# Two-layer transformer with routed experts: the input kept in six buffers for its residual, expert weights loaded one layer later, and idle TensorE products at the layers' end

**Trace summary.** The page is one execution under the profiler, slowest core; times in us unless marked ns, Lnnn a source line. Parts: engine busy times, 40 slices in busy tenths (PEclk is TensorE's granted clock), DMA queues, the critical chain, the costliest instruction groups (busy, mean ns, idle before and its releaser), DMA issues.

```text
span 601.8 us, 18854 instructions
## 1 busy us (share of the span) xinstructions
PE 537.8 (89%) x6051; PEld 331.1 (55%) x6052; DVE 476.7 (79%) x1352; ACT 419.4 (70%) x974; POOL 407.0 (68%) x899
## 2 busy tenths in 40 slices
PE   6999999999999998889999999999989934999991
PEld 3556666666665654444444444444444424899991
DVE  3777889988888989998898888888888252677772
ACT  2157777777776766678888888888877812887881
POOL 5357878878887987545666666666655651687773
PEclk9999999999999999999999999999999965999997
DMA  4767788898788766555555555556540015233310
GB/s 123 129 125 139 129 137 154 153 181 176 146 161 167 128 126 130 111 101 107 111 117 116 119 118 119 119 120 119 111 83 29 29 44 169 70 88 99 89 56 9
DMA packets 76794, 68.49 MB, mean 114 GB/s; under 512 B 11000, under 2 KB 67871, under 8 KB 76712
## 3 DMA queue, kind: packets, MB, share of 16 engines
q1 hardware_dynamic: 67784, 55.80, 46.6%
q10 hardware_dynamic: 6144, 5.27, 4.5%
q0 software_dynamic: 2784, 6.37, 3.0%
HBM read 44.26 MB, written 22.74 MB: 111 GB/s over the span
## 4 chain that ended last, share of the span: by engine, by line
PE 59%; DVE 13%; DMA 8%; issue 7%; POOL 5%; SPq 3%; ACT 3%; DVEq 0%; POOLq 0%
PE ps_max L533 13%; PE ps_acc L605 12%; DVE negmax L1020 8%; PE ps_max L812 5%; PE ps_x L655 4%; DMA xres<-in_L_attn_x_dram 4%; PE ps_acc L824 4%; PE ps_acc L679 3%; PE ps_mv L626 3%; DVE rest L1033 2%; PE ps_mv L824 2%; PE ps_max L541 2%; PE ps_exp L812 2%; DMA parts_dram<-parts 2%; POOL probs L1357 2%
## 5 line engine op out<-in xcount | busy, mean ns | idle before, releaser
L1020 DVE TENSOR_REDUCE negmax<-ps_max 128x2 f32<-128x512 f32 (+1 forms) x448 | 298.5, 680 | 53.3 <-PE ps_max L541 27.2
L850 ACT ACTIVATE probs<-ps_exp 128x512 f32<-128x512 f32 x448 | 254.3, 594 | 84.6 <-PE ps_exp L572 79.8
L533 PE MATMUL ps_max<-qk_ops 61*128 61x256 bf16 (+1 forms) x1024 | 163.3, 259 | 21.1 <-DVE negmax L1020 14.4
L572 PE MATMUL ps_exp<-qk_ops 64*128 64x256 bf16 (+1 forms) x1024 | 159.3, 260 | 0.9 <-ACT probs L850 0.6
L605 PE MATMUL ps_acc<-probs,v_aug 128*32 128x256 f32 (+1 forms) x2048 | 124.7, 359 | 2.1 <-POOL probs L1357 1.8
L533 PEld LDWEIGHTS ps_max<-qk_ops 61*128 61x128 bf16 x1024 | 60.3, 94 | 101.4 <-issue 46.2
L1357 POOL TENSOR_SCALAR_AFFINE_SELECT probs<-probs 128x256 f32<-128x256 f32 (+1 forms) x192 | 89.6, 482 | 12.3 <-ACT probs L850 10.5
L605 PEld LDWEIGHTS ps_acc<-probs,v_aug 128*32 128x32 f32 x2048 | 52.9, 109 | 49.8 <-issue 16.7
L1382 POOL TENSOR_TENSOR parts<-rest,parts 128x512 bf16<-128x512 f32 x32 | 37.1, 1159 | 40.6 <-ACT parts L898 38.6
L572 PEld LDWEIGHTS ps_exp<-qk_ops 64*128 64x128 bf16 x1024 | 61.2, 94 | 5.5 <-ACT probs L850 4.0
L541 PE MATMUL ps_max<-causal_g,shifted_b 64*128 64x128 bf16 (+1 forms) x384 | 59.3, 233 | 0.0
(11 more groups left out here) (147 smaller groups left out, 935.6 us busy)
## 6 DMA issues: line engine op xcount, KB each, us to landing
parts_dram<-parts SPq DMA_DIRECT2D x32, 384.0 KB, 3.8
qk_ops<-parts_dram SPq DMA_DIRECT2D x64, 192.0 KB
qk_ops<-parts_dram SPq DMA_DIRECT2D x64, 128.0 KB
trow<-rows_dram SPq DMA_DIRECT2D x39, 130.0 KB, 2.1
qk_ops<-parts_dram SPq DMA_DIRECT2D x64, 64.0 KB
x_dram<-yn SPq DMA_DIRECT2D x16, 131.0 KB, 4.5
xin<-x_dram SPq DMA_DIRECT2D x16, 131.0 KB, 2.4
xin<-in_L_attn_x_dram SPq DMA_DIRECT2D x16, 128.0 KB, 2.9
```

The costliest lines, as they stand in the source:

```text
L533: last = nc.tensor.matmul(bank[:, a * nk:(a + 1) * nk], q_ops[at:at + MAX_ROWS, r, h, blk * P:(blk + 1) * P], k_ops[at:at + MAX_ROWS, r, h ...
L572: last = nc.tensor.matmul(bank[:, w * nq:(w + 1) * nq], k_ops[at:end, r, h, kb * P:(kb + 1) * P], q_ops[at:end, r, h, q0:S], start=(w == 0 ...
L850: nc.scalar.activation(probs[:, hf, u], ps_exp[u % 2][:], ACT.Exp, scale=SCALE).then_inc(exp_done, 1)
L1020: nc.vector.tensor_reduce(dst, src, AX.X, ALU.max, negate=True).then_inc(max_reduced, 1)
```

**Starting point.**

| what | value |
|---|---|
| median of 3 runs | 605.05 us (604.26 to 605.95) |
| the profiled execution's own time | 603.84 us |
| its span in the profile | 601.8 us |
| TensorE busy (PE) | 537.8 us, 89% of the span |
| VectorE busy (DVE) | 476.7 us, 79% |
| ScalarE busy (ACT) | 419.4 us, 70% |
| GpSimd busy (POOL) | 407.0 us, 68% |
| DMA | 68.49 MB, mean 114 GB/s |

**Task.**

```python
def attn(x, Wq, Wk, Wv, Wo, bo):             # 16 heads of 8, causal
    q, k, v = split_heads(x @ Wq), split_heads(x @ Wk), split_heads(x @ Wv)
    scores = einsum('bhqd,bhkd->bhqk', q, k) / sqrt(8)
    scores = where(causal, -inf, scores)
    ctx = einsum('bhqk,bhkd->bhqd', softmax(scores), v)
    return merge_heads(ctx) @ Wo + bo

def ffn(x, ...):                             # pre-norm attention, then top-1 of 8 experts
    hn = layernorm(x, ln1_g, ln1_b)
    o = full_attention(hn @ wq + bq, hn @ wk + bk, hn @ wv + bv)   # no mask
    x = x + (o @ wo + bo)
    hn2 = layernorm(x, ln2_g, ln2_b).reshape(-1, 128)
    idx = argmax(hn2 @ gate_w + gate_b)      # one expert for each token
    y = relu(hn2 @ w1[e] + b1[e]) @ w2[e] + b2[e]   # 128 -> 512 -> 128, e = idx
    return x + y

x = layernorm(x + attn(x, ...))
out = layernorm(x + ffn(x, ...))
```

**Change tried.**

`xin` has six buffers in place of two, and the residual of a job is read from there, by the bias's addition and by `make_rows`; the second load and `xres` are gone. The load of an input waits until the job six before has used its buffer for the last time. The 16 expert weight loads are issued by ScalarE in slots 18 to 25 in place of 4 to 11. One store of padding rows moves from behind the plan into slot 20. TensorE gets products whose result nobody reads: 7 behind the last output projection, 7, 3 and 7 in the slot after it, and 32 after the last ranking. In the experts' step, the statistics of the last tile come ahead of the inversion of the tile before it.

```diff
--- before.py
+++ after.py
@@ -48,6 +48,7 @@
 ROWS_G = P // 2
 MASK_AT = 6 * HD
 AHEAD = 4
+INPUTS = 6
 UNITS = (6, 8)
 MAX_TURN = (3, 2)
 V_TURN = (5, 4)
@@ -160,8 +161,7 @@
         b1_in = sb("b1_in", [E * FC, P])
 
 
-        xin = sb("xin", [P, 2, BLK, X1_ROW])
-        xres = sb("xres", [P, 2, BLK, D])
+        xin = sb("xin", [P, INPUTS, BLK, X1_ROW])
         xhat = sb("xhat", [P, BLK, D])
         xT = sb("xT", [P, AHEAD, S])
 
@@ -239,7 +239,6 @@
         experts_in = sem("experts_in")
         biases_in = sem("biases_in")
         xin_in = [sem(f"xin_in{p}") for p in range(2)]
-        xres_in = [sem(f"xres_in{p}") for p in range(2)]
         parts_out = [sem(f"parts_out{p}") for p in range(2)]
         ops_in = [sem(f"ops_in{r}") for r in range(4)]
         mask_in = sem("mask_in")
@@ -351,23 +350,16 @@
                 k, g, p = n + d, i + (par + d) // 2, (par + d) % 2
                 if k >= 2:
                     hold(sp, x_turned, 2 * i + par + d - 1)
+                if k >= INPUTS:
+                    hold(sp, xb_ready, k - INPUTS + 1)
+                    if layer_of(k - INPUTS) == 1:
+                        hold(sp, row_tails, k - INPUTS - B + 1)
                 if layer_of(k) == 0:
-                    src, to = x[2 * g + p], xin[:, p, :, 0:D]
+                    src, to = x[2 * g + p], xin[:, k % INPUTS, :, 0:D]
                 else:
                     hold(sp, x1_out[p], 16 * (g - B // 2 + 1))
-                    src, to = x1_dram[2 * g + p - B], xin[:, p]
+                    src, to = x1_dram[2 * g + p - B], xin[:, k % INPUTS]
                 sp.dma_start(to, src.rearrange("(b p) f -> p b f", p=P)).then_inc(xin_in[p], 16)
-
-            def load_residual(i, par, n):
-                if n >= 2:
-                    hold(sp, y_ready, 2 * i + par - 1)
-                    if layer_of(n - 2) == 1:
-                        hold(sp, row_tails, 2 * i + par - 1 - B)
-                if layer_of(n) == 0:
-                    src = x[2 * i + par]
-                else:
-                    src = x1_dram[2 * i + par - B][:, 0:D]
-                sp.dma_start(xres[:, par], src.rearrange("(b p) f -> p b f", p=P)).then_inc(xres_in[par], 16)
 
             def store_parts(i, par, n, d):
 
@@ -480,8 +472,9 @@
                     load_columns()
                 if n == 3:
                     load_other_consts()
-                if is_job(n):
-                    load_residual(i, par, n)
+                if n == B + 4:
+                    hold(sp, consts_ready, CONST_STEPS)
+                    sp.dma_start(rows_dram[E * REGION:E * REGION + P], pad_rows[:]).then_inc(pads_out, 16)
                 if is_job(n - 2) and layer_of(n - 2) == 0:
                     store_x1(i, par, n)
                 if is_job(n + 1):
@@ -633,7 +626,7 @@
                 job = 2 * i + par + 4
                 if layer_of(k) == 0:
                     pe.wait_ge(xin_in[p], 16 * (i + 3))
-                    src = xin[:, p, :, 0:D]
+                    src = xin[:, k % INPUTS, :, 0:D]
                 else:
                     pe.wait_ge(xhat_ready, job - B + 1)
                     src = xhat
@@ -711,10 +704,10 @@
                                             start=(blk == 0), stop=(blk == BLK - 1), skip_group_check=True)
                 last.then_inc(ranked, 1)
 
-            def keep_busy(times):
+            def keep_busy(times, bank=ps_exp[0]):
 
                 for _ in range(times):
-                    nc.tensor.matmul(ps_exp[0][:], ident_b[:], shifted_b[:, 0:P].unsqueeze(1).to_broadcast([P, 4, P]),
+                    nc.tensor.matmul(bank[:], ident_b[:], shifted_b[:, 0:P].unsqueeze(1).to_broadcast([P, 4, P]),
                                      start=True, stop=True, skip_group_check=True)
 
             pe.wait_ge(consts_ready, IDENT_STEPS)
@@ -761,12 +754,21 @@
                         turn_oo(i, par, n)
                     if u == LATE_O[n <= B] + 1 and hf == 0 and is_job(n - 1):
                         project(i, par, n)
+                        if n == JOBS:
+                            pe.wait_ge(max_reduced, unit_base(JOBS, 1))
+                            keep_busy(7, ps_max[0])
                     if u in (3, 4) and hf == 1 and is_job(n + 4):
                         score_qk(i, par, n, u - 3)
                     if u == 6 and hf == 0 and is_job(n - 2) and layer_of(n - 2) == 1:
                         gate(i, par, n)
                     if u == 0 and hf == 0 and is_job(n - 3) and layer_of(n - 3) == 1:
                         rank(i, par, n)
+                        if n == JOBS + 1:
+                            keep_busy(7, ps_max[0])
+                    if u == 5 and hf == 0 and n == JOBS + 1:
+                        keep_busy(3, ps_max[0])
+                    if u == 6 and hf == 0 and n == JOBS + 1:
+                        keep_busy(7, ps_max[0])
 
             def slot(i, par, n):
                 if n == -2:
@@ -788,6 +790,7 @@
 
             run_slots(slot)
             rank((JOBS + 2) // 2, 0, JOBS + 2)
+            keep_busy(32, ps_max[0])
 
 
             pe.wait_ge(slots_ready, B)
@@ -923,8 +926,8 @@
                 for u in range(8):
                     if is_job(n) and u < UNITS[layer_of(n)]:
                         exp_unit(i, par, n, hf, u)
-                    if u == 4 and hf == 0 and 4 <= n < 4 + E:
-                        load_expert(n - 4)
+                    if u == 4 and hf == 0 and B + 2 <= n < B + 2 + E:
+                        load_expert(n - B - 2)
                     if u == MAX_TURN[n < B] and is_job(n + 1):
                         copy_max(i, par, n, 1, hf)
                     if u == 3 and hf == 0 and is_job(n + 3):
@@ -1328,13 +1331,16 @@
             def expert_step(i, t):
                 if 0 <= t - 1 < TILES:
                     add_t(i, t - 1)
+                if t == TILES:
+                    statistics_t(i, t - 1)
+                    mean_var_t(i, t - 1)
                 if 0 <= t - 2:
                     invert_t(i, t - 2)
-                if 0 <= t - 1 < TILES:
+                if 0 <= t - 1 < TILES - 1:
                     statistics_t(i, t - 1)
                 if 0 <= t - 2:
                     out_t(i, t - 2)
-                if 0 <= t - 1 < TILES:
+                if 0 <= t - 1 < TILES - 1:
                     mean_var_t(i, t - 1)
                 if t + 2 < TILES:
                     pick_expert(i, t + 2, 6 * i + t + 2)
@@ -1383,10 +1389,10 @@
 
             def add_bias(i, par, n):
 
-                hold(pool, xres_in[par], 16 * (i + 1))
+                hold(pool, xin_in[par], 16 * (i + 1))
                 if n >= 1:
                     hold(pool, y_ready, 2 * i + par)
-                nc.gpsimd.tensor_tensor(xb[:], xres[:, par], bo_all[:, layer_of(n)].unsqueeze(1).to_broadcast([P, BLK, D]),
+                nc.gpsimd.tensor_tensor(xb[:], xin[:, n % INPUTS, :, 0:D], bo_all[:, layer_of(n)].unsqueeze(1).to_broadcast([P, BLK, D]),
                                         ALU.add).then_inc(xb_ready, 1)
 
             def y_deviation(i, par, n):
@@ -1419,8 +1425,8 @@
                 if n + 4 > B:
                     hold(pool, x_turned, job + B)
                 for blk in range(BLK):
-                    ins = nc.gpsimd.tensor_scalar(xhat[:, blk], xin[:, p, blk, 0:D], xin[:, p, blk, D + 1:D + 2],
-                                                  xin[:, p, blk, D + 2:D + 3], ALU.mult, ALU.mult)
+                    ins = nc.gpsimd.tensor_scalar(xhat[:, blk], xin[:, (n + 4) % INPUTS, blk, 0:D], xin[:, (n + 4) % INPUTS, blk, D + 1:D + 2],
+                                                  xin[:, (n + 4) % INPUTS, blk, D + 2:D + 3], ALU.mult, ALU.mult)
                 ins.then_inc(xhat_ready, 1)
 
             def make_rows(i, par, n):
@@ -1430,7 +1436,7 @@
                 hold(pool, y_ready, job + B + 1)
                 if n - 3 >= B:
                     hold(pool, rows_out[p], 32 * (g - B // 2))
-                nc.gpsimd.tensor_tensor(rows[:, p, :, D:2 * D], y[:], xres[:, p], ALU.add)
+                nc.gpsimd.tensor_tensor(rows[:, p, :, D:2 * D], y[:], xin[:, (n - 1) % INPUTS, :, 0:D], ALU.add)
                 nc.gpsimd.tensor_copy(rows[:, p, :, TOKEN_AT].bitcast(I32), token_no[:]).then_inc(row_tails, 1)
                 if n == JOBS:
                     return
@@ -1580,7 +1586,6 @@
         @block.sync
         def _(sp):
             pad_regions(sp, range(0, E, 2))
-            sp.dma_start(rows_dram[E * REGION:E * REGION + P], pad_rows[:]).then_inc(pads_out, 16)
             sp.wait_ge(plan_ready, 1)
             for p in range(2):
                 sp.wait_ge(rows_out[p], 16 * B)
```

**Outcome.** Change in run time: -0.85%.

The changed kernel takes 599.38 us (median of 6 runs, 597.84 to 600.73) against 604.65 us (6 runs, 602.96 to 605.95): a ratio of 0.9915, 95% interval 0.9892 to 0.9937, so 0.85% or 5.3 us faster. The forecast was 600.2 us, range 596 to 604.5. The profiled execution took 598.63 us, with a span of 596.6 us against 601.8 us.

What follows compares the result with a forecast made beforehand. TensorE was taken as the first layer's limit, busy 161.2 of 165.5 us, disturbed by the residual's load. Terms -3.5 + 1.0 - 0.7 - 0.3 - 1.0 - 0.3 = -4.8 us gave 600.2 us, range 596 to 604.5.

Steps and rivals of the forecast that it cites:

- First layer, 3.5 us, more than the 2.1 us that regular slots of 12.93 us would give: First layer: no late masks wins 2.1 us over twelve slots; late masks elsewhere and departing expert traffic make 3.5 us.
- The experts' traffic leaving this layer gives something too: First layer: moving the expert weights' traffic out should add gain, within the 3.5 us estimate, without its own size.
- The experts' issues on ScalarE cost the second layer 1 us, at worst 6 us: Second layer: issues on ScalarE, guessed +1 us; worst case stalls exponentials 0.8 us per load, 606 us total; slower 0.08.
- The wait that moved ahead of the operand loads: Second layer: the load's row-tail wait moves ahead of the operand loads, which have slack; no cost counted.
- Idle products keep the clock up at the ranking, 0.7 us: Last gate and ranking: full clock gives 0.9 us, less 0.2 us for seven products outlasting VectorE's 1.3 us.
- One pad store fewer behind the plan, 0.3 us: End of the kernel: one pad store fewer gives 0.3 us.
- The first tiles, 1 us of a possible 2.5, because the clock falls again: First expert tiles: 32 products last 7 of 11 us before them; clock expected down again, so 1 of 2.5 us.
- The new order at the last tile, 0.3 us: Tail of the experts' step: the new order gives 0.3 us.

**Why the prediction was right in its total and in its main term, and where it missed.**

The main cause of the 5.3 us: the residual's load landed too late in the first layer, and it is gone. SyncE issued it behind the six operand loads of its slot, it landed 7.4 us after its issue (median), and GpSimd, which adds the bias to it, waited 9.1 us in nine of twelve slots. GpSimd works in order, so its masks came late, and TensorE, which is busy 97% of that stretch, waited for them: 5.2 us of waits of its weight loads for the masks, and none in the changed kernel. The load stands in the chain of waits itself, here in one slot of the kernel before (start us, us, what):

```profile
99.92 8.20 DMA xres<-in_L_attn_x_dram
108.20 0.53 POOL xb L1389
```

Slots of 13.10 us became slots of 12.78 us: 3.8 us over twelve slots, of 5.2 us in all between the two profiled spans. With the six buffers alone, everything else as before, twelve slots fell from 157.2 to 153.6 us and the kernel took 600.52 us. With the load kept and only issued first in its slot, it landed in 2.8 us and twelve slots took 154.8 us. So about 2.4 us are the place in the queue, and 1.4 us came only with the load gone; short waits for operands stand in the slots that stayed long, but whether its bytes or its place ahead of them cost that is open. With the load gone four profiles agree, at 153.37 to 153.39 us for the twelve slots; the kernel before and the one with the load first have one profile each. The Trainium skill, page "DMA: Bandwidth & Descriptors", section "Queues, rings and completion order", says that on each DMA engine descriptors are taken in the order of their ring; the move from 7.4 to 2.8 us agrees with it.

Point by point, by what the prediction said:

- *First layer, 3.5 us, more than the 2.1 us that regular slots of 12.93 us would give.* Right: 3.8 us. The 1.4 us beyond the 2.1 us had no row behind them, so that they came out is in part luck. What made it more than 2.1 us is that 12.93 us was not the floor: without late masks nine of twelve slots take 12.73 or 12.74 us. The slot that served as yardstick is the last of the twelve, and it takes 12.92 us in the changed kernel too, where nothing loads late.
- *The experts' traffic leaving this layer gives something too.* Right only together with the load. Moved alone, the expert loads gave 2.1 us in these slots, since the residual then came in time in nine of twelve; with the second load gone, the expert loads cost 0.2 us where they were, in one slot in which their issue held ScalarE for 1.63 us. The two gains can't be added.
- *The experts' issues on ScalarE cost the second layer 1 us, at worst 6 us.* This step failed for the changed kernel: the cost did not come. Twelve slots there, the expert loads' among them, take 179.32 us before and after, and 179.3 to 179.5 us in three more profiles with the loads there. In the timeline of ScalarE of the changed kernel, around one expert load (two issues of its queue, ACTq), that reads:

```profile
352.05 0.34 ACTq L857 DMA_DIRECT2D w_all<-in_L_ffn_w_dram  x1
352.28 0.58 ACT L853 ACTIVATE probs<-ps_exp 128x512 f32<-128x512 f32 x1
352.42 0.82 ACTq L858 DMA_DIRECT2D w_sb<-in_L_ffn_w_dram  x1
353.28 0.60 ACT L853 ACTIVATE probs<-ps_exp 128x512 f32<-128x512 f32 x1 [0.42 <-issue]
```

  The exponential behind the issues comes 0.42 us late, and ScalarE, which is otherwise idle for more than that in each slot, makes it up. The cost can come all the same: in the kernel that only had the expert loads moved, one issue held ScalarE for 1.99 us, and that slot took 15.75 us in place of 14.96 us, 0.8 us more. It happened once in the 40 expert loads of five profiles. The wait that moved ahead of the operand loads cost nothing either, as forecast.
- *Idle products keep the clock up at the ranking, 0.7 us.* Right: from the last projection to the last ranking 8.0 us fell to 7.35 us, and with the products left out it was 7.9 and 8.4 us. The gate's matmuls took 0.61 us in place of 1.03 us. Seven products take 1.67 us and fit into the gaps. The Trainium skill, page "TensorE: Matmul & The Clock Gate", section "Wait — 56ns, not 53.3ns?", puts back-to-back matmuls of 512 columns 215.7 ns apart at full clock; 32 in 7.07 us here, 221 ns each, agree.
- *One pad store fewer behind the plan, 0.3 us.* It fits: ranking to first tile 11.2 us with it, 10.8 us without; over all profiles 11.0 to 11.3 us in the four kernels that kept it there and 10.7 to 10.8 us in the four without. It was not changed alone.
- *The first tiles, 1 us of a possible 2.5, because the clock falls again.* The size is right, 1.0 us, the course is not quite: the clock was still at 1.00 when the first tile came, and fell 1.4 us later, for 3.4 us. Part of it is chance. In the kernel before, the clock was down for the first 6.7 us of the tiles, and they took 84.5 us. Five more profiles whose clock was down when the first tile came had 4.6 to 6.0 us of it and took 83.5 to 84.4 us, about the longer the more; the two with the products, at 3.4 us, took 83.4 and 83.5 us. So the products give 0 to 1 us here, and most of the 1.0 us could have come without them: in one profile without products the tiles took 83.5 us. On one chip the kernel with them took 598.75 us and without them 599.68 us, a difference within the uncertainty.
- *The new order at the last tile, 0.3 us.* This step failed, with its sign: it costs 0.4 us. The last tile's result is ready earlier, but the one before it later, and GpSimd scatters them one after the other. The timeline of GpSimd before:

```profile
590.49 0.98 POOL L1565 DMA_INDIRECT out_dram<-zout,tokens  x1 [1.18 <-DVE zout L1321]
591.97 1.00 POOL L1565 DMA_INDIRECT out_dram<-zout,tokens  x1 [0.50 <-issue]
593.28 0.98 POOL L1565 DMA_INDIRECT out_dram<-zout,tokens  x1 [0.30 <-issue]
```

  and after:

```profile
584.90 0.98 POOL L1571 DMA_INDIRECT out_dram<-zout,tokens  x1 [1.17 <-DVE zout L1324]
586.80 0.98 POOL L1571 DMA_INDIRECT out_dram<-zout,tokens  x1 [0.92 <-DVE zout L1324]
588.08 0.99 POOL L1571 DMA_INDIRECT out_dram<-zout,tokens  x1 [0.30 <-issue]
```

  The next to last scatter comes 1.90 us behind the one before it in place of 1.48 us, and the last follows 1.28 us later, against 1.31 us. From the last product to the last scatter it is 4.2 us in all four profiled kernels with the old order and 4.6 us in all four with the new one.

That the total came so close is partly luck, as the two misses went opposite ways: 1 us of cost in the second layer that did not come, against 0.7 us at the tail. The 0.5 us more at the start are the spread of single profiles, since kernels with the same start as before reach the same point 0.5 us later than its profile too.

**What to carry to other kernels.**

When an engine waits for a small load, look at what stands ahead of it in its queue before counting bytes: here 128 KB took 7.4 us behind operands and 2.8 us ahead of them, and data that is still in SBUF needs no load at all. Two changes that relieve the same wait don't add up; run each alone before crediting either. A load issued by a busy engine is cheap on average and not always: the same issue took 0.45 us most often and 1.99 us once, and the long one held up TensorE. At the tail, follow the engine that issues last through its in-order list: making the last result early is worth nothing if it delays the one that must go out before it.

**What the runs showed of the hardware.**

The granted clock fell after the work had come back. In the changed kernel the 32 products ended at 496.4 us, TensorE was idle to the first tile at 499.94 us and busy for 0.39 us of the next whole microsecond, from 500 to 501, and the clock went to 0.50 at 501.4 us, in a stretch of full work, and back to 1.00 at 504.8 us; in its second profile the same fall and rise came at 500.8 and 504.2 us. And when it fell around the last projection differed between two profiles of the kernel without products, 481.9 us against 481.5 us for projections that began at 481.2 and 481.5 us; the ranking came 7.94 and 8.44 us behind them.

The issue of one and the same 256 KB load from ScalarE took from 0.45 us (the most frequent) to 1.99 us in 64 cases, with two above 1.2 us.
